# A gated cross-attention and mixture-of-experts layer: the feed-forward stage as one block, slots gathered by token, their outputs stored from ScalarE's queue

### Which function is being tuned?

```python
x = x + tanh(g_xattn[0]) * attention(layernorm(x), ctx_4096, Wq, Wk, Wv, Wo)  # 32 heads of 128, 4 kv heads
x = x + tanh(g_ffn[0]) * ffn(layernorm(x))

def ffn(xt):                                       # 2048 x 512
    scores = softmax(xt @ router_w + router_b) + router_bias            # 16 experts in 4 groups
    # the 2 groups with the highest maxima are kept, and of those the 2 best experts
    gate = zeros((T, E)).at[arange(T)[:, None], idx].add(vals)
    y = sum over e of gate[:, e] * (silu(xt @ ew1[e] + eb1[e]) * (xt @ ew2[e] + eb2[e]) @ ew3[e] + eb3[e])
    z = silu(xt @ sw1 + sb1) * (xt @ sw2 + sb2) @ sw3 + sb3             # shared, 256 inner, two halves of 128
    return y + z
```

### What does the change do?

`stage_two` no longer fills the slot table with zeros, and VectorE takes the statistics of the second layer norm there, behind each addition to `y`:

```diff
-                sp.dma_start(slots_v[t], zeros[:].to_broadcast([P, PER_OCTET, D])).then_inc(cleared, 16)
...
+            def moments(tile, pairs):
+                dve.wait_ge(added, pairs)
+                dve.bn_stats(stats[:, tile, :], y[:, tile, :]).then_inc(stats_made, 1)
...
+                if j % 2 == 0 and s.at_least(6):
+                    tile = 4 * o + (j - 6) // 2
+                    moments(tile % TILES if isinstance(tile, int) else tile, 4 * s.t + (j - 4) // 2)
```

```diff
-            for n in range(TILES):
-                for i in range(2):
-                    pool.indirect_dma_start(
-                        out=scratch["slots_x"],
-                        out_offset=bass.IndirectOffsetOnAxis(ap=moe["rows"][:, i, n:n + 1], axis=0),
-                        in_=normed[:, n, :], in_offset=None).then_inc(scattered, 16)
...
-            pe.matmul(ps_rank[:, TILES * E:2 * TILES * E], ones_r[:], masks, start=True, stop=True).then_inc(ranked, 1)
+            for k in range(1, TILES + 1):
+                last = pe.matmul(ps_rank[:, k * E:], ones_r[:], masks[:, 0:(TILES + 1 - k) * E],
+                                 start=False, stop=k == TILES)
...
+            for i in range(2):
+                dve.tensor_tensor(hot_col[i][:, :, 0], along(columns[:]), spread(column[:, i], COLS),
+                                  ALU.is_equal).then_inc(hot_col_made, 1)
+            for i in range(2):
+                dve.tensor_tensor(hot_row[i][:], along(lanes[:]), spread(lane[:, i], P),
+                                  ALU.is_equal).then_inc(hot_row_made, 1)
...
+            for i in range(2):
+                pool.wait_ge(hot_col_made, i + 1)
+                pool.tensor_tensor(hot_col[i][:, :, 1], hot_col[i][:, :, 0],
+                                   choice_gates[:, i].unsqueeze(2).to_broadcast(wide), ALU.mult).then_inc(token_col_made, 1)
+                pool.wait_ge(token_col_made, 2 * i + 1)
+                pool.tensor_tensor(hot_col[i][:, :, 0], hot_col[i][:, :, 0],
+                                   token_numbers[:].unsqueeze(2).to_broadcast(wide), ALU.mult).then_inc(token_col_made, 1)
...
+                for n in range(TILES):
+                    last = pe.matmul(ps_slots, hot_row[i][:, n], hot_col[i][:, n].rearrange("p k s -> p (k s)"),
+                                     start=i == 0 and n == 0, stop=i == 1 and n == TILES - 1)
...
+            for s in range(SLOTS):
+                r = s % 2
+                if s >= 2:
+                    pool.wait_ge(turned, 2 * s - 2)
+                for half in range(2):
+                    pool.indirect_dma_start(
+                        out=rows_in[r][:, half], out_offset=None, in_=xn,
+                        in_offset=bass.IndirectOffsetOnAxis(
+                            ap=moe["slot_token"][:, 2 * s + half:2 * s + half + 1], axis=0),
+                        bounds_check=T - 1, oob_is_err=False).then_inc(x_in[r], 16)
```

The third biases are no longer a product of their own (48 matmuls of 512 columns and 16 additions) but one more pass in each of 16 tiles of the shared expert's first down product. The engines start on slot 0 when that half of the shared expert has been added, without a block's end between:

```diff
-                    three_pass(pe, ps_b3[n % 2][:], gates_hi[i % 2][:, tokens], gates_lo[i % 2][:, tokens],
-                               b3_hi[:], b3_lo[:], True, True).then_inc(b3_done, 1)
...
+            if extra is not None:
+                stacked, b3 = extra
+                last = pe.matmul(self.ps_down[i][:], stacked[:, 512 * o + P * i:512 * o + P * i + P], b3[:],
+                                 start=False, stop=True)
...
+            act.wait_ge(shared[0].y_added, TILES)
             xs_high(0, 0)
```

In the slots SyncE issues the weights alone, now with 2 KB in one piece for each partition where there were four of 512 bytes. ScalarE scales a slot's output with its gates and issues the store itself. GpSimd's gathers behind the slots add into `y` on their way, a token's second row only after its four tiles' first rows have landed:

```diff
                 for i, name in enumerate(("L0_ffn_ew1", "L0_ffn_ew2")):
                     sp.dma_start(w_raw[r][:, i].rearrange("p (c n) -> p c n", c=C),
-                                 a[name][e].rearrange("(c p) n -> p c n", p=P)).then_inc(w_in[r], 16)
+                                 a[name][e].rearrange("(p c) n -> p c n", c=C)).then_inc(w_in[r], 16)
...
-                sp.wait_ge(y_out_made, 2 * s + 2)
-                sp.dma_start(slots_y[s], y_out[r][:]).then_inc(y_stored[r], 16)
...
+                    act.activation(y_out[r][:, half], ps_down[2 * r + half][:], ACT.Copy,
+                                   scale=moe["slot_gate"][:, c]).then_inc(y_out_made, 1)
+                act.wait_ge(y_out_made, 2 * s + 2)
+                act.dma_start(slots_y[s], y_out[r][:]).then_inc(y_stored[r], 16)
...
+            for o in range(OCTETS):
+                for i in range(2):
+                    if i:
+                        pool.wait_ge(combined[o], 64)
+                    for n in range(4 * o, 4 * o + 4):
+                        pool.indirect_dma_start(
+                            out=y[:, n, :], out_offset=None, in_=scratch["slots_y"],
+                            in_offset=bass.IndirectOffsetOnAxis(ap=moe["rows"][:, i, n:n + 1], axis=0),
+                            compute_op=ALU.add).then_inc(combined[o], 16)
```

More of the change, by code:

```diff
@@ L767, in _ @@
             add_pair(Step(16, 3), TILES - 1)
+            moments(TILES - 1, STEPS // 2)
+            for tile in range(8, TILES):
+                aggregate(tile)
         @block.tensor
@@ L883, with __init__ @@
 class SharedHalf:
-    def __init__(self, b, half, ps_up, ps_down, y, moe):
+    def __init__(self, b, half, work, weights, ps_up, ps_down, y, moe):
         self.half, self.ps_up, self.ps_down, self.y, self.moe = half, ps_up, ps_down, y, moe
[L890 to L897, removed]
+        self.silu, self.h_sb, self.h_hi, self.h_lo = work
+        self.w_hi, self.w_lo = weights
         self.raw_in = b.sem(f"s_raw_in{half}")
@@ new lines, in stage_three @@
+        work = [[b.sb(f"s_{name}{i}", [P, 512], dt) for i in range(2)]
+                for name, dt in (("silu", F32), ("h_sb", F32), ("h_hi", F32R), ("h_lo", F32R))]
+        weights = [(b.sb(f"sw_hi{half}", [P, 3, 512], F32R), b.sb(f"sw_lo{half}", [P, 3, 512], F32R))
+                   for half in range(2)]
+        with ExitStack() as early:
+            e = Buffers(nc, early)
+            normed = e.sb("normed3", [P, RING, D])
+            sw_raw = [e.sb(f"sw_raw{half}", [P, 3, 512]) for half in range(2)]
+            logits_t = e.sb("logits_t", [2 * E, 2, 512])
@@ new lines, in stage_three @@
+        with ExitStack() as middle:
+            e = Buffers(nc, middle)
+            hot_row = [e.sb(f"hot_row{i}", [P, TILES, P]) for i in range(2)]
+            hot_col = [e.sb(f"hot_col{i}", [P, TILES, 2, COLS]) for i in range(2)]
+            nowhere = e.sb("nowhere", [P, COLS])
+            slot_hot = e.sb("slot_hot", [E, ROOM], F32R)
+            place = e.sb("place", [P, 2, TILES])
+            lane_u = e.sb("lane_u", [P, 2, TILES], mybir.dt.uint32)
+            std = e.sb("std3", [P, TILES])
+            rstd = e.sb("rstd3", [P, TILES])
+            eps = e.sb("eps3", [P, 1])
+            rw_raw = e.sb("rw_raw", [P, C, E])
+            rw = e.sb("rw", [P, C, 2, E], F32R)
+            rb = e.sb("rb", [P, E])
+            rbias = e.sb("rbias", [P, E])
+            fold = e.sb("fold", [2 * E, E])
+            b3_raw = e.sb("b3_raw", [3 * 32, D])
+            b3 = e.sb("b3", [3 * 32, D], F32R)
+            stacked = e.sb("stacked", [3 * 32, T], F32R)
+            bias_rows = [e.sb(f"bias_rows{i}", [E, P]) for i in range(2)]
+            bias_rows_hi = [e.sb(f"bias_rows_hi{i}", [E, P], F32R) for i in range(2)]
+            bias_rows_lo = [e.sb(f"bias_rows_lo{i}", [E, P], F32R) for i in range(2)]
+            shared_rows = e.sb("shared_rows", [4, P])
+            logits = e.sb("logits", [P, TILES, E])
+            probs = logits
+            scores = e.sb("scores", [P, TILES, E])
+            masked = e.sb("masked", [P, TILES, E])
+            marks = e.sb("marks", [P, TILES, E])
+            chosen = [e.sb(f"chosen{i}", [P, TILES, E]) for i in range(2)]
+            mask = e.sb("mask", [P, TILES + 1, E], F32R)
+            gates = e.sb("gates3", [P, TILES, 3, 32])
+            choice_gates = e.sb("choice_gates", [P, 2, TILES])
+            before = e.sb("before", [P, E, E])
+            lower = e.sb("lower", [P, GROUPS, GROUPS])
+            thresholds = e.sb("thresholds", [P, T // SLOT])
+            slot_numbers = e.sb("slot_numbers", [P, ROOM])
+            partition = e.sb("partition", [P, 1])
+            lanes = e.sb("lanes", [P, P])
+            columns = e.sb("columns", [P, COLS])
+            token_numbers = e.sb("token_numbers", [P, TILES])
+            order = e.sb("order", [P, E])
+            earlier = e.sb("earlier", [P, P])
+            earlier_r = e.sb("earlier_r", [P, P], F32R)
+            row = e.sb("row", [P, TILES])
+            group_max = e.sb("group_max", [P, TILES, GROUPS])
+            beats = e.sb("beats", [P, TILES, GROUPS, GROUPS])
+            ties = e.sb("ties", [P, TILES, GROUPS, GROUPS])
+            rank = e.sb("rank", [P, TILES, GROUPS])
+            full = ties[:].rearrange("p n g h -> p (n g h)")[:, 0:E * (T // SLOT)].rearrange("p (e k) -> p e k", e=E)
+            slots_of = e.sb("slots_of", [P, E])
+            pairs = beats[:].rearrange("p n g h -> p n (g h)")
```

(195 more changed lines are left out.)

713 lines of the change are left out of this document (250 added, 463 removed).

### Where does the old version spend its time?

The page is one execution under the profiler, slowest core; times in us unless marked ns, Lnnn a source line. Parts: engine busy times, 40 slices in busy tenths (PEclk is TensorE's granted clock), DMA queues, the critical chain, the costliest instruction groups (busy, mean ns, idle before and its releaser), DMA issues. The chain is left out here.

```text
span 1629.9 us, 26092 instructions
## 1 busy us (share of the span) xinstructions
PE 1489.5 (91%) x9089; PEld 1306.6 (80%) x9089; DVE 965.4 (59%) x1656; ACT 765.8 (47%) x2011; POOL 69.2 (4%) x84
## 2 busy tenths in 40 slices
PE   7999969999999999999999999999985767888894
PEld 5888868999999999899999899999973445877773
DVE  5322237666667656567666577656655764666648
ACT  3211136555556555556555466555542302676640
POOL 0000000000000000000000000000000052000025
PEclk9999989999999999999999999999997957999997
DMA  7555452211422211331221223112100034899967
GB/s 236 148 167 165 136 186 92 98 65 45 149 91 72 94 69 45 105 136 65 72 98 39 92 90 131 66 50 92 65 1 22 1 136 165 266 299 300 301 213 254
DMA packets 135382, 200.32 MB, mean 123 GB/s; under 512 B 8645, under 2 KB 75241, under 8 KB 131194
## 3 DMA queue, kind: packets, MB, share of 16 engines
q1 hardware_dynamic: 130106, 182.31, 34.2%
q0 software_dynamic: 5184, 16.78, 3.0%
HBM read 128.28 MB, written 70.78 MB: 122 GB/s over the span
## 5 line engine op out<-in xcount | busy, mean ns | idle before, releaser
L79 PE MATMUL ps_q<-xt,wq_hi 128*128 128x256 f32 x1024 | 302.5, 295 | 10.9 <-DMA xt<-x_scratch 10.9
L81 PE MATMUL ps_q<-xt,wq_hi 128*128 128x256 f32 x1024 | 291.8, 285 | 0.0
L80 PE MATMUL ps_q<-xt,wq_lo 128*128 128x256 f32 x1024 | 291.8, 285 | 0.0
L660 ACT ACTIVATE s_sb<-s_sb,nmax 128x128 f32<-128x128 f32 x512 | 199.6, 391 | 130.0 <-DVE nmax L728 130.0
L726 DVE TENSOR_TENSOR s_sb<-ps_s,s_cross 128x512 f32<-128x512 f32 x128 | 88.5, 692 | 241.6 <-ACT s_cross L649 241.6
L79 PEld LDWEIGHTS ps_q<-xt,wq_hi 128*128 128x128 f32 x1024 | 198.8, 194 | 11.5 <-DMA xt<-x_scratch 11.3
L649 ACT ACTIVATE s_cross<-ps_s 128x512 f32<-128x512 f32 x128 | 76.4, 597 | 278.6 <-PE ps_s L795 278.6
L79 PE MATMUL ps_y<-wo_hi,o_hi 128*128 128x512 f32 x512 | 203.0, 397 | 0.9 <-DVE y L716 0.9
L80 PE MATMUL ps_y<-wo_hi,o_lo 128*128 128x512 f32 x512 | 203.3, 397 | 0.0
L81 PE MATMUL ps_y<-wo_lo,o_hi 128*128 128x512 f32 x512 | 203.2, 397 | 0.0
L80 PEld LDWEIGHTS ps_q<-xt,wq_lo 128*128 128x128 f32 x1024 | 198.9, 194 | 0.0
(11 more groups left out here) (231 smaller groups left out, 3027.3 us busy)
## 6 DMA issues: line engine op xcount, KB each, us to landing
xt<-x_scratch SPq DMA_DIRECT2D x32, 1024.0 KB, 4.9
w_raw<-in_L_ffn_ew SPq DMA_DIRECT2D x93, 256.0 KB, 3.7
slots_x<-zeros SPq DMA_DIRECT2D x16, 1024.0 KB, 5.0
rows_in<-slots_x SPq DMA_DIRECT2D x31, 512.0 KB, 5.8
slots_y<-y_out SPq DMA_DIRECT2D x31, 512.0 KB, 5.0
v_full<-v_out SPq DMA_DIRECT2D x64, 128.0 KB, 2.6
k_full<-k_out SPq DMA_DIRECT2D x16, 512.0 KB, 2.8
w_raw<-in_L_xattn_Wq SPq DMA_DIRECT2D x16, 512.0 KB, 4.2
```

What stands on the lines that cost most here:

```text
L79: pe.matmul(out, w_hi, x_hi, start=first, stop=False)
L80: pe.matmul(out, w_lo, x_hi, start=False, stop=False)
L81: return pe.matmul(out, w_hi, x_lo, start=False, stop=last)
L660: last = act.activation(s_sb[:, i], s_sb[:, i], ACT.Exp, bias=nmax[:, i:i + 1], accum_out=sums[:, i:i + 1])
```

### How long did it take before?

| what | value |
|---|---|
| median of 3 runs | 1630.97 us |
| the profiled execution's own time, and its span | 1631.72 us, 1629.9 us |
| granted TensorE clock over the span | 0.959 |
| PE busy (1) | 1489.5 us, 91% |
| VectorE, ScalarE, GpSimd busy (1) | 965.4, 765.8, 69.2 us |
| first instruction of `stage_three` (timeline) | 1242.84 us |
| DRAM read, written over the span (3) | 128.28, 70.78 MB |

### What was predicted before the run?

The prediction took TensorE to bound attention and DMA the slots, with PE and ScalarE close behind. Its terms, 3 - 38 - 15 + 11 = -39 us, gave 1592 us, 8 in 10 between 1568 and 1622.

### Did it help?

New time over old: 1.0188, so slower.

The kernel became slower: 1660.15 us, the median of 8 runs from 1656.88 to 1663.52, for 1629.78 us before in 8 runs. The ratio is 1.0188 with a 95% interval from 1.0172 to 1.0203. The profiled execution has a span of 1660.5 us.

The account below looks back on a forecast made before the run.

Parts of the forecast that it names:

- the sum: Whole kernel: 3 us for attention, -38 before the slots, -15 in the slots, +11 at the end, making -39 us.
- Attention hardly changes (3 us): Attention, 1243 us of the span: bound by TensorE, zero stores go, VectorE takes some 64 statistics in its gaps; 3 us allowed.
- In front of the slots 38 us fall away: Before the slots: 18 us off the bias product, about 15 off routing, about 15 added by one-hot products, about 20 hidden.
- the terms made 24: Before the slots: the 24 us bias product goes; about 15 us of routing work saved, about 15 of one-hot products added.
- the bias pass of 6 us: Before the slots: one pass in four of the 24 us bias product remains, near 6 us.
- The term of 20 us: Before the slots: block end, first loads and the loop's slow start (clock 0.76) are hidden behind the shared half, about 20 us.
- In the slots DMA is the limit, then 5.6 us with everything close: -15 us: 31 slots: DMA-limited at 6.1 us each; fewer gathered rows give 5.2, PE wants 5.3; 5.6 expected, 15 us saved.
- The store costs half a microsecond: In the slots: ScalarE wants 4.3 us a slot and half a microsecond more for the store.
- The end grows by 11 us: Behind the slots: GpSimd waits four times for a landing, 4 x 4 us, less VectorE's dropped additions: 11 us more.
- the 5 us credited for VectorE's additions: Behind the slots: additions VectorE no longer does are deducted from 4 x 4 us of waits, leaving 11 us.
- The way to a slower kernel: Slots held at 7.5 us by gathers and ScalarE's wait (+43 us), adding gathers landing at half speed (+25): 1675 us; slower 0.07.
- its 11 and 25 us: Behind the slots: 11 us reckoned growth, plus 25 us more if adding gathers land at half the speed.

### Why was the prediction wrong?

The prediction was 1592 us, a gain of 39; the kernel took 1660.15 us for 1629.78, a loss of 30. The main cause of the loss is behind the slots: GpSimd's gathers add into `y` on their way, and a token's second row waits for its first. With plain gathers and VectorE's additions put back and nothing else changed, the stretch from the last output copy to the end took 58.8 us for 93.6 and the kernel 1625.2 us. The second cause is ScalarE's store, 15.6 us: with it alone moved back to SyncE the kernel took 1644.5 us. With both undone it took 1607.7 us, less than before the change. Against the sum, two steps failed most: the slots, where 15 us less were forecast and 15.1 more measured, and the end, 36.3 us more for the forecast 11.

**Attention hardly changes (3 us).** Right: 1.8 us.

**In front of the slots 38 us fall away.** The direction held, the size did not: 22.6 us. The shared expert's first down product starts 17.4 us earlier in the stage (83.7 us after its start for 101.1), where the terms made 24: the bias product gone, and the shorter routing just paid for by the one-hot work. One thing in that stretch cost more than it needed: TensorE stands idle for 9.4 us before the one-hot product, for GpSimd's part of it, of which the first instruction took 7.13 us while VectorE worked and the like one later 1.85. That this explains most of the missing 7 us is likely, but no run shows it. From the first down product to the first turn it is 30.0 us for 35.3, a gain of 5, where the hidden block end, loads and slow start, less the bias pass of 6 us that comes in here, were put at 14. The term of 20 us for the former was too large. Between the last addition of the shared half and slot 0's turn there were 7.2 us before and 0.1 after. The prediction took 1382.8 as the first turn; that was slot 1's, slot 0's was at 1379.2. And there was no slow start to hide: the turns of slots 0 to 5 lay 26.8 us apart before, at a clock of 0.76 at first, and 26.0 after; five steady slots of the kernel before took 30.

**In the slots DMA is the limit, then 5.6 us with everything close: -15 us.** This step failed; the slots took 15.1 us more. That DMA was a limit before is right: rows of the kernel before end on loads, and its share was 0.88. The failure was to give ScalarE its busy time, 4.3 us and half a microsecond for the store, and to set that beside TensorE's 5.3 as if it had room. ScalarE stands in a circle with VectorE: it waits 1.4 us a slot for a result that VectorE makes only after it has taken the low parts of the weights, and for those it needs ScalarE's own weights copy. That wait was there before the change, 39.4 us over 29 slots, and the quickest slots took 5.6 us with it; so 5.6 us was the floor of the old loop and not what the new one would reach. The output copy with a scale takes 0.68 us for 0.59 and comes twice, which adds 0.2 us a slot, some 6 us in all (read from the traces, not tested alone). The store adds 0.75 us. That makes the 6.6 us of the kernel after, and the lighter DMA load (0.67 for 0.88) could not be turned into time. With the store back on SyncE the slot was 5.8 us where no load was late, but loads were late in five slots, and the slots took 192.4 us in all; with the plain gathers back as well they took 188.9 us. So even without the store's cost the slots gave 1 to 4.5 us of the forecast 15.

**The store costs half a microsecond.** The price of the issue was near, 0.38 us; wrong was to add it to a busy time and not to the circle. The store right behind the copies makes ScalarE wait for the end of its own copy (0.16 us), then issue (0.38), then start the next one (0.11), and the next copy no longer starts 0.1 us before the last has ended. In a slot that waits for no load that is 0.75 us, 23 us over 31 slots as an estimate; 15.6 us came back when it was moved, because late loads then showed in some slots. The Trainium skill, in "DMA: Bandwidth & Descriptors", section "Issuing engines are not separate DMA queues", says that issuing on several engines saves only the sequencer's time to initiate, usually small beside the transfer. The trace agrees on the size, 0.38 us of issue beside a median of 3.0 us to landing; but the 0.38 us stood on the engine that the loop waited for.

**The end grows by 11 us.** Right in direction, wrong in size: 36.3. The term of the sum was four waits of 4 us, at 1.25 us a gather, less VectorE's additions. It put the addition itself at nothing: an adding gather takes GpSimd 1.54 us and 0.30 to the next, for 0.95 and 0.30 of a plain one. With the same order and the addition left out, the tail was 68.7 us, so the addition costs 25 us, 19 of them in GpSimd's instructions and 5 in its waits. The remaining 10 down to 58.8 are the difference to gathers into buffers of their own, which don't wait for a landing. The four waits measured 22.2 us, not 16; without the addition they measured 17.4. With the adding gathers kept and all first rows issued before any second row, so that the waits fall away, the tail was 76.1 us. And the 5 us credited for VectorE's additions did not exist: with the additions back, GpSimd's stream of gathers ran on without a wait, so they are hidden beside it.

**The way to a slower kernel** that the prediction named, gathers and stores that hold up the slots, and adding gathers that land slowly, had both places in it. In the slots it named ScalarE's wait for its own copies, priced at 7.5 us a slot where all slots together came to 6.7 on average. For the tail its 11 and 25 us make the 36 that were measured, but by luck: it reckoned with landings at half the speed, and most of the 25 us were GpSimd's own longer instructions. GpSimd's gathers in the slots, which it named too, held up nothing in the trace: GpSimd waits 4.2 us a slot for the turn that frees its buffer. This way was given 7%.

### What carries over to other kernels?

- An engine with idle time is not an engine with room. Before work is moved onto it, follow one turn of the loop through its timeline: where its waits are for an engine that waits for it, they belong to the loop's length, and work added to it is paid for. Here the rows of the kernel before showed that circle already.
- When a stream of GpSimd gathers sets a stretch, a cheaper-looking way that makes each gather longer is paid once for every gather, here 32 x 0.6 us; additions on an engine that idles beside it cost nothing here.
- After a large rewrite that moves the time little, put the marks of both traces side by side first: here -23, +15 and +36 us stood behind a difference of 30.

### What did the runs show of the hardware?

- A gather of 128 rows of 2 KB that adds on its way takes GpSimd 1.54 us for 0.95 without the addition. The same 8.39 MB went in 4,608 packets for 2,560, and while such gathers ran without a stop the DMA engines were 0.96 busy at 169 GB/s, for 0.80 at 245 GB/s with plain ones.
- A two-input instruction of GpSimd on 128 x 992 values took 7.13 us while VectorE ended one comparison and ran two more with 2,048 values (4.47 us together), and such instructions took 1.85 us each the next three times, with VectorE idle. The Trainium skill, in "SBUF — State Buffer", section "Who interferes with whom", says that a VectorE instruction with two SBUF inputs contends with a GpSimd instruction that reads SBUF; the trace agrees, though no run here took the comparisons away.
- A store in ScalarE's stream was followed by a gap of 0.2 to 0.5 us even where its wait and its issue lay behind a running copy; what fills it was not taken apart.
